# Halves for image 0's queries and keys, banks of their own for its turned queries, and a new order of work

## The edit

For image 0, normalising, high part, remainder and mid part run as two halves, keys first, each with its own signal; the low part has a signal for each half for all images, keys first. The turned queries of image 0 go to PSUM banks 6 and 7 instead of 0 and 1 and are copied out by VectorE instead of ScalarE. The small `keep` transfer is issued after the others and has a semaphore of its own. All lists of order and the warm-up counts are replaced. Cut to its core, with the beginnings of the lists:

```diff
 PLAN_PE
-a_xt.0 table_0.0 a_qkv.0 table_1.0 sums_1.0 a_xt.1 a_tk.0 sums_2.0 a_qkv.1 a_tq.0 table_2.0 a_s0.0 conv_weights.0 a_s1.0 a_xt.2
+table_0.0 a_xt.0 table_1.0 a_qkv.0 a_xt.1 sums_1.0 sums_2.0 a_qkv.1 a_tq.0 a_tk.0 table_2.0 a_s0.0 conv_weights.0 a_xt.2 a_s1.0
 PLAN_ACT
-a_xnt.0 lscale_exp.0 table_0.0 a_sq.0 table_1.0 a_hi.0 a_mid.0 a_xnt.1 a_kt.0 a_sq.1 a_qt.0 table_2.0 a_hi.1 a_xnt.2
+lscale_exp.0 table_0.0 a_xnt.0 table_1.0 a_xnt.1 a_sq.0 a_hi.0 a_mid.0 a_sq.1 a_kt.0 table_2.0 a_xnt.2 conv_weights.0 a_hi.1
 PLAN_DVE
-a_st.0 a_xn.0 pads_a.0 a_st.1 lscale_min.0 pads_a.1 pads_a.2 a_ss.0 a_nw.0 a_qn.0 a_xn.1 weights_1.0 a_r1.0 weights_2.0 a_lo.0
-a_st.2 a_xn.2 weights_3.0 a_ss.1 a_nw.1 a_qn.1 a_mx0.0 a_mx1.0 a_r1.1 a_nx.0 bias_8.0 a_q2.0 a_lo.1 a_ss.2 a_nw.2 a_qn.2 a_mx0.1
+a_st.0 a_xn.0 a_st.1 lscale_min.0 pads_a.0 a_xn.1 a_st.2 weights_1.0 a_ss.0 a_nw.0 a_qn.0 weights_2.0 a_r1.0 pads_a.1 a_lo.0
+a_xn.2 a_ss.1 a_qt.0 a_nw.1 a_qn.1 weights_3.0 a_mx0.0 a_mx1.0 a_nx.0 bias_8.0 a_r1.1 a_q2.0 a_lo.1 pads_a.2 a_ss.2 a_nw.2
...
-WARM = {"a_xt.1": 3, "a_s0.1": 3, "a_x2t.1": 2, "a_x2t.2": 3, "gam1.2": 6, "c_xt.0": 11, "c_q.0": 1, "c_xt.2": 1,
-        "c_stt0.0": 3, "c_proj.0": 2}
+WARM = {"a_s1.1": 3, "a_nm.1": 1, "a_x2t.1": 1, "a_x2t.2": 2, "gam1.2": 8, "c_xt.0": 14, "c_q.1": 3, "c_s0.1": 1,
+        "c_stt0.0": 4, "c_ont.0": 1}
...
+        QT_BANK = (6, 0, 0)
...
 def a_qn(i):
+    n = TILES * HEADS
+    parts = ((n, 2 * n), (0, n)) if i == 0 else ((0, 2 * n),)
+    for a0, a1 in parts:
+        v.tensor_tensor(qn[:, i, HD * a0:HD * a1].rearrange("p (a n) -> p a n", n=HD), ...
+                        rn[:, i % 2, a0:a1].to_broadcast([P, a1 - a0, HD]), ALU.mult).then_inc(sem("a_qn"), 2 // len(parts))
...
 def a_hi(i):
-    act.wait_ge(*at("a_qn", i))
-    for x in range(2):
+    for k, x in enumerate((1, 0)):
+        act.wait_ge(*at("a_qn", i, k + 1 if i == 0 else 2))
         a.copy(high(i, x), thrice(halves(qn, i, x))).then_inc(sem("a_hi"), 1)
...
+def a_qt(i):
+    dve.wait_ge(*at("a_tq", i))
+    v.tensor_copy(stacks_t[:, i, 0], psb[:, QT_BANK[i]:QT_BANK[i] + 2, 0:HP * P]).then_inc(sem("a_qt"), 1)
...
 def a_tk(i):
-    pe.wait_ge(*at("a_lo", i))
+    pe.wait_ge(*at("a_lo", i, 1))
     stacks_turned(i, 1).then_inc(sem("a_tk"), 1)
 def a_tq(i):
-    banks.take([0, 1], "a_qt", i)
-    warm(f"a_tq.{i}", 0)
-    stacks_turned(i, 0).then_inc(sem("a_tq"), 1)
+    banks.take([QT_BANK[i], QT_BANK[i] + 1], "a_qt", i)
+    warm(f"a_tq.{i}", QT_BANK[i])
+    pe.wait_ge(*at("a_lo", i))
+    stacks_turned(i, 0, QT_BANK[i]).then_inc(sem("a_tq"), 1)
```

More of the change, by code:

```diff
@@ L86 @@
 PLAN_PE = """
-a_xt.0 table_0.0 a_qkv.0 table_1.0 sums_1.0 a_xt.1 a_tk.0 sums_2.0 a_qkv.1 a_tq.0 table_2.0 a_s0.0 conv_weights.0 a_s1.0 a_xt.2
-a_qkv.2 a_nm.0 a_stt0.0 a_tk.1 a_stt1.0 a_tq.1 a_pv0.0 a_s0.1 a_s1.1 a_pv1.0 a_osel.0 a_nm.1 a_stt0.1 a_ont.0 a_tk.2 a_proj.0
-bias_turn.0 a_tq.2 a_stt1.1 a_s0.2 a_x2t.0 a_s1.2 a_y1.0 a_pv0.1 a_pv1.1 a_nm.2 a_osel.1 a_stt0.2 a_ont.1 a_stt1.2 a_proj.1
-a_pv0.2 a_pv1.2 a_osel.2 a_x2t.1 a_ont.2 a_proj.2 a_y1.1 a_x2t.2 a_y1.2 gam1.2 w2m.0 w2m.1 w2m.2 gam2.2 c_xt.0 c_q.0 c_conv.0
@@ new lines @@
+a_qkv.2 a_nm.0 a_stt0.0 a_tk.1 a_stt1.0 a_tq.1 a_pv0.0 a_s0.1 a_s1.1 a_pv1.0 a_osel.0 a_nm.1 a_ont.0 a_stt0.1 a_proj.0 a_tk.2
+a_stt1.1 a_tq.2 a_x2t.0 bias_turn.0 a_s0.2 a_s1.2 a_y1.0 a_pv0.1 a_pv1.1 a_nm.2 a_osel.1 a_stt0.2 a_ont.1 a_stt1.2 a_proj.1
+a_pv0.2 a_pv1.2 a_osel.2 a_ont.2 a_x2t.1 a_proj.2 a_y1.1 a_x2t.2 a_y1.2 gam1.2 w2m.0 w2m.1 w2m.2 gam2.2 c_xt.0 c_q.0 c_xt.1
+c_conv.0 c_tq.0 c_q.1 c_tt.0 c_xt.2 c_offs.0 c_conv.1 c_conv.2 c_tt.1 c_sel0.0 c_offs.1 c_sel1.0 c_tt.2 c_sel2.0 c_offs.2 c_sm.0
@@ new lines @@
+c_sel0.1 c_kv.0 c_sel1.1 c_sel2.1 c_tq.1 c_sel0.2 c_sm.1 c_sel1.2 c_tk.0 c_sel2.2 c_s0.0 c_s1.0 c_kv.1 c_q.2 c_s2.0 c_s3.0
+c_sm.2 c_s4.0 c_s5.0 c_tk.1 c_s0.1 c_s1.1 c_q2.0 c_stt0.0 c_stt1.0 c_stt2.0 c_tq.2 c_stt3.0 c_s2.1 c_pv0.0 c_s3.1 c_stt4.0
+c_pv1.0 c_stt5.0 c_s4.1 c_kv.2 c_s5.1 c_pv2.0 c_osel.0 c_q2.1 c_ont.0 c_stt0.1 c_proj.0 c_stt1.1 c_stt2.1 c_tk.2 c_stt3.1
+c_stt4.1 c_x3t.0 c_stt5.1 c_pv0.1 c_pv1.1 c_up0.0 c_s0.2 c_s1.2 c_pv2.1 c_up1.0 c_gate.0 c_s2.2 c_s3.2 c_dn0.0 c_osel.1 c_up2.0
@@ L100 @@
+c_up3.0 c_s4.2 c_s5.2 c_ont.1 c_up4.0 c_proj.1 c_up5.0 c_dn1.0 c_q2.2 c_dn2.0 c_stt0.2 c_x3t.1 c_stt1.2 c_stt2.2 c_gate.1
+c_up0.1 c_stt3.2 c_pv0.2 c_stt4.2 c_stt5.2 c_dn3.0 c_pv1.2 c_pv2.2 c_dn4.0 c_osel.2 c_dn5.0 c_up1.1 c_ont.2 c_up2.1 c_dn0.1
+c_proj.2 c_up3.1 c_dn1.1 c_dn2.1 c_up4.1 c_up5.1 c_x3t.2 c_dn3.1 c_up0.2 c_gate.2 c_dn4.1 c_dn5.1 c_up1.2 c_up2.2 c_dn0.2
+c_dn1.2 c_up3.2 c_dn2.2 c_up4.2 c_up5.2 c_dn3.2 c_dn4.2 c_dn5.2
 """
 PLAN_ACT = """
-a_xnt.0 lscale_exp.0 table_0.0 a_sq.0 table_1.0 a_hi.0 a_mid.0 a_xnt.1 a_kt.0 a_sq.1 a_qt.0 table_2.0 a_hi.1 a_xnt.2
@@ new lines @@
+a_sq.2 a_mid.1 signs_1.0 a_exp0.0 a_kt.1 a_exp1.0 a_qt.1 a_ot.0 a_hi.2 a_mid.2 a_oc.0 a_exp0.1 a_kt.2 a_exp1.1 a_qt.2 signs_2.0
+a_x2c.0 bias_put.0 a_y1c.0 a_ot.1 a_oc.1 a_exp0.2 a_exp1.2 a_ot.2 a_oc.2 a_x2c.1 a_y1c.1 a_x2c.2 gelus.2 c_xnt.0 c_xp.0 c_qh.0
+c_xnt.1 c_qm.0 c_xp.1 c_qt.0 c_tg.0 c_xnt.2 c_xp.2 c_th.0 c_qh.1 c_qm.1 c_tg.1 c_hy0.0 c_hy1.0 c_tg.2 c_th.1 c_th.2 c_xsc.0
+c_hy0.1 c_hy1.1 c_kh.0 c_km.0 c_qt.1 c_hy0.2 c_hy1.2 c_xsc.1 c_kt.0 c_kh.1 c_km.1 c_xsc.2 c_qh.2 c_kt.1 gelu_table.0 c_qm.2
@@ L112 @@
+c_exp0.0 c_exp1.0 c_exp2.0 c_exp3.0 c_qt.2 c_exp4.0 c_exp5.0 c_kh.2 c_ot.0 c_km.2 c_oc.0 c_exp0.1 c_exp1.1 c_exp2.1 c_exp3.1
+c_x3c.0 c_kt.2 c_exp4.1 c_exp5.1 c_h0.0 c_ot.1 c_h1.0 c_ge.0 c_h2.0 c_oc.1 c_h3.0 c_h4.0 c_h5.0 c_exp0.2 c_x3c.1 c_exp1.2
+c_exp2.2 c_exp3.2 c_ge.1 c_exp4.2 c_exp5.2 c_ot.2 c_h0.1 c_h1.1 c_oc.2 c_h2.1 c_h3.1 c_h4.1 c_h5.1 c_x3c.2 c_h0.2 c_ge.2 c_h1.2
+c_h2.2 c_h3.2 c_h4.2 c_h5.2
 """
 PLAN_DVE = """
-a_st.0 a_xn.0 pads_a.0 a_st.1 lscale_min.0 pads_a.1 pads_a.2 a_ss.0 a_nw.0 a_qn.0 a_xn.1 weights_1.0 a_r1.0 weights_2.0 a_lo.0
@@ L116 @@
-a_st.2 a_xn.2 weights_3.0 a_ss.1 a_nw.1 a_qn.1 a_mx0.0 a_mx1.0 a_r1.1 a_nx.0 bias_8.0 a_q2.0 a_lo.1 a_ss.2 a_nw.2 a_qn.2 a_mx0.1
-a_mx1.1 a_nx.1 a_r1.2 a_on.0 a_q2.1 a_lo.2 a_x1.0 a_x2n.0 a_mx0.2 a_mx1.2 a_nx.2 a_q2.2 a_on.1 a_x1.1 a_x2n.1 a_on.2 a_x1.2
-a_gm.0 a_x2n.2 a_gm.1 a_gm.2 gx1.2 gr1.2 qs1.2 clip.0 clip.1 clip.2 gm2.0 gm2.1 gm2.2 gx2.2 gr2.2 qs2.2 clip2.0 x2.0 c_st.0
-c_xn.0 clip2.1 x2.1 clip2.2 c_qr.0 c_st.1 x2.2 c_st.2 c_xn.1 c_ql.0 c_cs.0 c_xn.2 c_cn.0 c_qr.1 c_cs.1 c_cn.1 c_ql.1 c_hat.0
@@ L120 @@
[L120 to L123, removed]
@@ L124 @@
-c_ym0.2 c_ym1.2
+a_st.0 a_xn.0 a_st.1 lscale_min.0 pads_a.0 a_xn.1 a_st.2 weights_1.0 a_ss.0 a_nw.0 a_qn.0 weights_2.0 a_r1.0 pads_a.1 a_lo.0
+a_xn.2 a_ss.1 a_qt.0 a_nw.1 a_qn.1 weights_3.0 a_mx0.0 a_mx1.0 a_nx.0 bias_8.0 a_r1.1 a_q2.0 a_lo.1 pads_a.2 a_ss.2 a_nw.2
+a_qn.2 a_mx0.1 a_mx1.1 a_nx.1 a_on.0 a_r1.2 a_q2.1 a_lo.2 a_x1.0 a_x2n.0 a_mx0.2 a_mx1.2 a_nx.2 a_q2.2 a_on.1 a_gm.0 a_x1.1
+a_on.2 a_x2n.1 a_x1.2 a_x2n.2 a_gm.1 a_gm.2 gx1.2 gr1.2 qs1.2 clip.0 clip.1 clip.2 gm2.0 gm2.1 gm2.2 gx2.2 gr2.2 qs2.2 clip2.0
@@ new lines @@
+x2.0 clip2.1 c_st.0 x2.1 c_st.1 c_xn.0 c_xn.1 clip2.2 c_qr.0 c_ql.0 x2.2 c_st.2 c_xn.2 c_cs.0 c_cn.0 c_hat.0 c_qr.1 c_cs.1
+c_ql.1 c_cn.1 c_cs.2 c_cn.2 c_w0.0 c_w1.0 c_w2.0 c_hat.1 c_hat.2 c_w0.1 c_kr.0 c_w1.1 c_w2.1 c_kl.0 c_w0.2 c_w1.2 c_w2.2 c_mx0.0
+c_mx1.0 c_mx2.0 c_kr.1 c_mx3.0 c_kl.1 c_mx4.0 c_mx5.0 c_qr.2 c_nx.0 c_mx0.1 c_q2c.0 c_mx1.1 c_ql.2 c_mx2.1 c_mx3.1 c_mx4.1
+c_mx5.1 c_nx.1 c_kr.2 c_on.0 c_q2c.1 c_kl.2 c_x3.0 c_xn3.0 c_mx0.2 c_mx1.2 c_gs.0 c_mx2.2 c_mx3.2 c_on.1 c_pr.0 c_mx4.2 c_mx5.2
@@ L125 @@
+c_nx.2 c_x3.1 c_q2c.2 c_gt.0 c_xn3.1 c_gs.1 c_ym0.0 c_pr.1 c_on.2 c_gt.1 c_ym1.0 c_x3.2 c_xn3.2 c_ym0.1 c_gs.2 c_ym1.1 c_pr.2
+c_gt.2 c_ym0.2 c_ym1.2
 """
 PLAN_POOL = """
-a_ln.0 pool_pads.0 a_ln.1 bias_cut.0 a_ln.2 repad.0 late.0 a_ln2.0 a_ln2.1 a_ln2.2 c_ln.0 c_xz.0 repad.1 c_sh.0 c_ln.1 c_ln.2
-c_cr.0 c_xz.1 c_sh.1 c_sh.2 c_cr.1 repad.2 c_cr.2 c_xz.2 c_ln3.0 c_ln3.1 c_rank.0 c_rank.1 c_ln3.2 c_rank.2
+a_ln.0 a_ln.1 pool_pads.0 a_ln.2 bias_cut.0 a_ln2.0 late.0 a_ln2.1 a_ln2.2 repad.0 c_ln.0 c_ln.1 c_xz.0 repad.1 c_sh.0 c_ln.2
@@ L130 @@
+c_sh.1 repad.2 c_xz.1 c_cr.0 c_sh.2 c_cr.1 c_cr.2 c_xz.2 c_ln3.0 c_rank.0 c_ln3.1 c_rank.1 c_ln3.2 c_rank.2
 """
@@ L311, in build_program @@
         counts = dict(b_dg=2, b_cl=MT, b_h=MT, a_y1=2, a_y1m=2, a_gm=2, a_mx=2, a_s=2, a_st=2, a_exp=2, c_xn=2, c_cn=2, c_mx=6, c_exp=6, c_pv=3, c_h=6, c_w=3, c_sel=3, c_sy=2, c_hy=2, c_y=2, c_o=2 * TILES * 2, c_s=6, c_st=6, c_xp=4, c_up=6,
-                      a_mv=2, a_xn=2, a_x2n=2, c_xn3=2, a_hi=2, a_mid=2, a_mv2=2, c_mv=2, c_cmv=2, c_mv3=2, c_sh=2, stored=16, wc_set=2)
+                      a_mv=2, a_xn=2, a_x2n=2, c_xn3=2, a_qn=2, a_r1=2, a_lo=2, a_hi=2, a_mid=2, a_mv2=2, c_mv=2, c_cmv=2, c_mv3=2, c_sh=2, stored=16, wc_set=2)
         moved = ("stored",)
@@ L425, in _ @@
                 sp.dma_start(packed[name][:], A[name]).then_inc(sem("in3"), 16)
-            sp.dma_start(keep[:], A["keep"]).then_inc(sem("in3"), 16)
             for name in L4:
@@ L430, in _ @@
```

(50 more changed lines are left out.)

## The computation

```python
xw = windows(roll(layernorm(x)))                 # 8 x 8 windows
q, k, v = split_heads(xw @ qkv_w.T + qkv_b)      # 12 heads of 8
qn = q / norm(q); kn = k / norm(k)
attn = softmax(qn @ kn.T * scale + bias + mask)
x = x + roll_back((attn @ v) @ proj_w.T + proj_b)
t = t + ffn_8bit(layernorm(t))   # absmax over groups of three images: max over the whole group
x = x + deformable_attention(layernorm(x))       # second layer
t = t + top2_of_4_experts(layernorm(t))
```

## Where the time went without the edit

| | |
|---|---|
| Time, median of 3 runs | 207.62 us (207.14 to 208.74) |
| The profiled execution: own time, span | 208.83 us, 207.0 us |
| Spans of the eight cores | 203.0 to 207.0 us |
| Busy share of the span, TensorE / VectorE / ScalarE / GpSimd | 86 / 58 / 51 / 17% |
| Mean granted TensorE clock, core shown | 0.941 of full speed |

### One profiled run, no edit

One profiled execution on the slowest core, in us unless ns is written; L12 is line 12 of the kernel. 1 busy time (PEld: TensorE's weight loads), 2 busy tenths in 40 slices (PEclk: granted clock), 3 DMA queues, 4 the chain that ended last, 5 costly groups with the idle time before them and its releaser, 6 DMA issues.

```text
span 207.0 us, 4703 instructions; the slowest of 8 cores (203.0 to 207.0 us)
## 1 busy us (share of the span) xinstructions
PE 177.6 (86%) x1889; PEld 125.2 (60%) x1889; DVE 120.2 (58%) x323; ACT 105.0 (51%) x182; POOL 35.8 (17%) x125
## 2 busy tenths in 40 slices
PE   8629897889788876997998998689679999999993
PEld 3217464657564763897965664434444786788883
DVE  4786999646256646521468958956734973152321
ACT  2445987392424601236062564669389468735720
POOL 4711062010110003521210000000010024510500
PEclk9967999999979799579999999969999999999999
DMA  5935600000000000000000000000000000000000
GB/s 121 257 132 101 230 2 3 3 5 3 3 0 0 3 0 2 0 0 3 0 0 3 0 3 0 0 0 3 0 3 2 2 3 0 0 22 0 22 0 19
DMA packets 3185, 4.92 MB, mean 24 GB/s; under 512 B 1230, under 2 KB 2524, under 8 KB 3164
## 3 DMA queue, kind: packets, MB, share of 16 engines
q1 hardware_dynamic: 2876, 4.36, 7.8%
q10 hardware_dynamic: 288, 0.27, 0.5%
HBM read 4.32 MB, written 0.31 MB: 22 GB/s over the span
## 4 chain that ended last, share of the span: by engine, by line
PE 65%; DVE 16%; ACT 9%; issue 5%; POOL 2%; DMA 1%; DVEq 0%; ACTq 0%; POOLq 0%
PE ps L1344 55%; PE ps L1437 5%; DVE nmax_c L947 3%; ACT prob L1292 3%; PE ps L1360 2%; PE ps L1353 2%; DVE wprod L938 2%; DMA x_all<-in_x 1%; DVE stacks_t L979 1%; ACT hx L1164 1%; POOL rstd_a L503 1%; ACT stacks_t L1153 1%; POOL rstd_cc L503 1%; ACT stacks_t L1158 1%; ACT stacks L1142 1%
## 5 line engine op out<-in xcount | busy, mean ns | idle before, releaser
L947 DVE TENSOR_REDUCE nmax_c<-ps 128x4 f32<-128x1024 f32 x18 | 21.6, 1219 | 8.8 <-PE ps L1344 8.6
L1344 PE MATMUL ps<-stacks_t 64*64 64x64 bf16 (+1 forms) x432 | 18.0, 224 | 5.0 <-DVE nmax_c L947 2.0
L1292 ACT ACTIVATE prob<-ps 128x1024 f32<-128x1024 f32 x18 | 17.7, 1037 | 6.0 <-PE ps L1344 6.0
L1344 PEld LDWEIGHTS ps<-stacks_t 64*64 64x64 bf16 (+1 forms) x432 | 7.9, 103 | 19.7 <-issue 6.5
L1344 PE MATMUL ps<-turned_x,we 128*128 128x256 f32 x72 | 18.3, 388 | 0.0
L1344 PE MATMUL ps<-we,hidden 128*128 128x96 f32 x144 | 18.3, 278 | 0.0
L1344 PEld LDWEIGHTS ps<-we,hidden 128*128 128x128 f32 x144 | 17.0, 192 | 1.1 <-issue 1.0
L1437 PE MATMUL ps<-identb,stacks 128*128 128x128 bf16 x216 | 16.0, 227 | 0.5 <-DVE stacks L748 0.4
L1344 PE MATMUL ps<-conv,xpp 128*128 128x96 f32 x108 | 15.7, 318 | 0.5 <-issue 0.5
L1344 PEld LDWEIGHTS ps<-conv,xpp 128*128 128x128 f32 x108 | 15.5, 234 | 0.6 <-issue 0.6
L1322 ACT ACTIVATE hidden<-ps 128x512 f32<-128x512 f32 x18 | 10.6, 598 | 10.1 <-PE ps L1344 10.1
(11 more groups left out here) (250 smaller groups left out, 331.5 us busy)
## 6 DMA issues: line engine op xcount, KB each, us to landing
we<-in_we SPq DMA_DIRECT2D x1, 768.0 KB, 6.1
sample<-in_sample SPq DMA_DIRECT2D x1, 672.0 KB, 8.4
hidden<-in_ffn SPq DMA_DIRECT2D x1, 577.5 KB, 5.6
we<-in_we SPq DMA_DIRECT2D x1, 576.0 KB, 7.1
conv<-in_conv SPq DMA_DIRECT2D x1, 545.0 KB, 7.2
hy<-bt_scratch SPq DMA_DIRECT2D x8, 42.4 KB
x_all<-in_x SPq DMA_DIRECT2D x3, 96.0 KB, 3.5
out<-u_hid SPq DMA_DIRECT2D x3, 96.0 KB, 1.7
```

Source lines behind the costliest of these rows:

```text
L947: v.tensor_reduce(dst, src, AX.X, ALU.max, negate=True).then_inc(sem("c_mx"), 1)
L1292: a.activation(prob[:, k % 4, :], flat(4 + 2 * (k % 2), 1024), ACT.Exp, scale=float(HD) ** -0.5).then_inc(sem("c_exp"), 1)
L1344: return m.matmul(o, l, r, start=start, stop=stop)
```

## Timing with the edit

New time over old: 1.0197, so slower.

The changed kernel takes 214.13 us (median of 6 runs, 211.34 to 215.86) where the kernel before took 208.45 us beside it (207.14 to 209.57). The ratio is 1.0197, 95% interval 1.0139 to 1.0255: about 4.1 us slower. Three of the changed kernel's six runs were in a slower state and are left out of the ratio, which is why it stands for less than the 5.7 us between the medians. It takes longer than the top of the predicted range.

The account below looks back on a forecast made before the run. Image 0's dependent chain was taken to bound the start, the engines together behind it. About 1.5 plus 1.5 us removed, 1.3 given back, scores 1.7 earlier; about 1.9 expected at the end: 205.7 us, range 202.8 to 208.4.

Parts of the forecast that it names:

- A gain of 1.9 us: Whole kernel: about 1.9 us expected at the end, for a predicted time of 205.7 us.
- Image 0's scores start 1.7 us earlier: Start of the program: image 0's shortened chain lets its scores begin some 1.7 us earlier, after about 1.3 us given back.
- The 3.0 us to be removed: Image 0's chain from square to query copy: about 1.5 us from banks and copies, about 1.5 us more from halving.
- separate banks and copies: Image 0's turns run back to back into banks 6 and 7, VectorE's copy beside ScalarE's: about 1.5 us goes.
- working in halves: Image 0's split: ScalarE's split and mid parts overlap VectorE's remainders, about 1.5 us more.
- 9.6 was forecast: Image 0's square on ScalarE, behind image 1's turned input: start at 9.6 instead of 8.5 us.
- A gain for image 0 counts as far as the other images follow: Quantisation's maximum needs all three images, so image 0's gain counts only as far as images 1 and 2 follow.
- Image 1's norm moves at least as far: Image 1's input is turned earlier, so its norm should move at least as far as image 0's scores, some 1.7 us.
- the full stretch of 25 to 30 us: VectorE, busy 4.64 of 5 us there, was to take on the 0.96 us query copy in its fullest stretch.
- The new order behind the maximum counts as nothing: Behind the quantisation's maximum: the new order was counted as no gain or loss.
- The granted clock: Later order: a lower granted clock losing some 2 us, named only within the strongest way to the other side.
- the far side: Delayed square and full VectorE eat the gain, later order loses some 2 us at lower clock: 209.7 us; no own chance.

## Review

### Why the prediction was wrong

A gain of 1.9 us was forecast, and the kernel became about 4.1 us slower (ratio 1.0197, 1.0139 to 1.0255). The main cause has two parts. The larger lies ahead of the quantisation's first maximum, which came at a median of 71.2 us instead of 67.5 over the eight cores: with the new lists TensorE is at 1.2 GHz for much of 21 to 29 us on seven of the eight, where it must run the convolution's weights, image 2's turn and image 0's second scores in a row. The one core that kept 2.4 GHz there had its first maximum at 68.46 us, the seven others at 70.24 to 72.65; of two cores whose first scores began at the same moment (22.76 and 22.77 us), the one at the lower clock had its first maximum 1.8 us later. With the new lists and only the table load below put back, four cores kept 2.4 GHz there, and theirs came at 66.88 to 68.17 us, much as before the change (66.59 to 68.11). The smaller is the load of ScalarE's function table, 1.28 us, moved by the new list from a wait ahead of the maximum to the path behind it; with the load alone put back, the stretch between the two maxima was as before on all cores, and the ratio 1.0109 (1.0025 to 1.0194).

Point by point:

- **Image 0's scores start 1.7 us earlier.** This step failed. They started at 22.98 instead of 22.32 us on the slowest core. The prediction followed only the image's own chain, and left out what stands ahead of the scores in TensorE's list: the bias table's product, whose data came back from DRAM only at 21.4 us. One term of the sum was mis-sized as well. The 3.0 us to be removed were half for separate banks and copies and half for working in halves. The first half came nearly whole: from the end of the split to the end of the last copy it took 4.42 instead of 5.81 us, 1.4 us less. The halves, with VectorE's weight work moved in among them, brought 0.7 us instead of 1.5 (7.13 instead of 7.87 us from the square to the end of the split), and with the changed pieces in the old lists only 0.1 us. The square started at 9.99 us where 9.6 was forecast. So the copies ended 0.64 us earlier (21.54 instead of 22.18), not 1.7, before any wait for the bias table. The 1.9 us at the end was also more than the 1.7 at the scores, and no term stood for the difference.
- **A gain for image 0 counts as far as the other images follow.** The caution was right, and its size wrong: nothing counted. With the changed pieces in the old lists both copies ended 2 us earlier and the kernel took 208.86 us, ratio 1.0033 (0.9986 to 1.0081). With the bias table's wait removed as well the scores came some 0.5 us earlier on the median core, and the ratio was 1.0061 (1.0022 to 1.0101): image 0's maximum on VectorE stands behind image 1's norm, and started at 23.84 to 25.59 us. The kernel before showed it already: the scores began at 22.32 us and the maximum at 23.73, right behind that norm. VectorE's list set the pace, not the chain that was shortened.
- **Image 1's norm moves at least as far.** It moved, though not as far as 1.7 us: its last multiplication started at 21.83 instead of 23.25 us. The gain ended at image 0's second scores, at 26.75 instead of 24.29 us. VectorE's new copy fell at 18.97 us, not in the full stretch of 25 to 30 us against which it was weighed; in the old lists it did hold the norm up, by some 0.7 us.
- **The new order behind the maximum counts as nothing.** Its arithmetic in stage c did (127.8 us before, 127.6 after, from the second maximum to the end), but the table load, visible in the diff as one moved word, cost 1.28 us at the stage's entry.
- **The granted clock** was named only for the far side, at 209.7 us, and in the later stages. The first attention was left out of it. TensorE was at 1.2 GHz from 14 to 18 us before the change too, but in 22 to 26 us, where it had been 1.00 on all eight cores, it became 0.50 to 0.72 on seven.

What the runs don't settle is what makes the clock fall on one core and not on its neighbour. One rival was not tested: TensorE's wait for the bias table's data. Before, no core waited for it ahead of that product; in the changed kernel all eight did, for 0.87 to 1.95 us, and with the load alone put back the four cores that kept their clock had waited 0 to 0.66 us and the four others 1.23 to 1.89. Against it stand three cores that kept the clock after 1.07 to 1.18 us with the changed pieces in the old lists, and, with twenty-two more products, three that lost it after 0.41 to 0.54 us. The changed kernel without that trip was not run.

Ten more products of ones kept seven cores at full clock, with first maxima at 66.45 to 68.63 us, but the eighth core set the time at a ratio of 1.0183 (1.0082 to 1.0284). Twenty-two of them, with the load back, moved the fall to 23 us on six cores (ratio 1.0141, 1.0095 to 1.0187), though the one core at full clock throughout took 201.4 us, less than any core in the profile of the kernel before (203.0 to 207.0 us, at mean clocks of 0.941 to 0.975). Moving image 0's second scores ahead of the weights' product is no cure either: they then wait 1.5 us for the bias table's copy out of their banks, and the kernel took 215.95 us, ratio 1.0343 (1.026 to 1.0426). So the cost of the half clock is shown by cores of one kernel beside each other, and no edit of the new lists that was tried removes it from all eight.
